# The first layer's selective scan: its order of work around the preparation of the next piece

## The diff under test

Within the scan stage the numbers that place work in the steps are changed. The next piece's step sizes are written into b_ps after step 1 and not after step 4, the softplus parts follow from step 1 on, its logarithm goes into b_ps (a new entry "l" in the list of turns, after the product of step 4) and no longer in place in SBUF, and VectorE's sum, which reads it there, moves to step 4 ahead of the scan (it was in step 10, behind the scan). GpSimd's product with u follows the same number, so it moves from step 10 to step 4. GpSimd's B products are made six steps ahead and not three, their loads are issued six steps ahead and not four, the turned steps are scaled one step earlier, y is added three steps behind and not four, and y is stored in step 3 and not 4. TensorE takes its turns at b_ps ahead of the turn back, and the y sum of a piece's first step waits for that of the second; ScalarE takes its turns ahead of the second half of a scaling.

```diff
--- before.py
+++ after.py
@@ -661,15 +661,16 @@
             S = G * N
             ON_POOL = (1, 7, 12)
             ON_DVE = N - len(ON_POOL) - TURNED
-            FETCH = 4
-            V_AT = 4.5
+            FETCH = 6
+            V_AT = 1.5
+            L_AT = 4.5
             T_AT = 13.5
-            LEAD = 3
-            SOFT_AT = 5
-            SUM_AT = 10
-            KEEP_AT = 4
-            AHEAD = 3
-            LAG = 4
+            LEAD = 4
+            SOFT_AT = 1
+            SUM_AT = 4
+            KEEP_AT = 3
+            AHEAD = 6
+            LAG = 3
 
             def on_pool(s):
                 return s % N in ON_POOL
@@ -687,6 +688,7 @@
             pool_steps = [s for s in range(S) if on_pool(s)]
             turns = sorted([(s, "b", s) for s in dve_steps]
                            + [(N * g + V_AT, "v", g + 1) for g in range(G - 1)]
+                           + [(N * g + L_AT, "l", g + 1) for g in range(G - 1)]
                            + [(N * g + T_AT, "t", g + 1) for g in range(-1, G - 1)])
 
             def turns_between(lo, hi):
@@ -790,11 +792,13 @@
                     def b_ps_free(at):
 
                         if at == 0:
-                            pe.wait_ge(st["v_copied"], 1)
+                            pe.wait_ge(st["delta_done"], 1)
                             return
                         key, what, n = turns[at - 1]
                         if what == "v":
                             pe.wait_ge(st["v_copied"], n + 1)
+                        elif what == "l":
+                            pe.wait_ge(st["delta_done"], n + 1)
                         elif what == "t":
                             pe.wait_ge(st["du_t_kept"], n + 1)
                         else:
@@ -802,6 +806,8 @@
 
                     def take(at):
                         key, what, n = turns[at]
+                        if what == "l":
+                            return
                         b_ps_free(at)
                         if what == "v":
                             delta_rows(n)
@@ -826,11 +832,14 @@
                     for at in turns_between(-N, 1):
                         take(at)
                     for s in range(S + LAG):
+                        for at in turns_between(s + 1, s + 2):
+                            take(at)
                         if s + 1 < S and on_turn(s + 1):
                             turn_back(s + 1)
-                        for at in turns_between(s + 1, s + 2):
-                            take(at)
-                        if s >= LAG:
+                        n = (s - LAG) % N
+                        if s >= LAG and n == 1:
+                            sum_y(s - LAG - 1)
+                        if s >= LAG and n != 0:
                             sum_y(s - LAG)
 
                 @block.scalar
@@ -855,11 +864,13 @@
                            .then_inc(st["exp_done"], 1)
 
                     def soft_ln(g):
+
                         act.wait_ge(st["exp_done"], g + 1)
-                        act.activation(delta[:, g % 2, :], delta[:, g % 2, :], ACT.Ln, bias=1.0)\
-                           .then_inc(st["ln_done"], 1)
-
-                    soft = (soft_abs, soft_exp, soft_ln)
+                        if g >= 1:
+                            act.wait_ge(st["dbu_done"], dve_until[N * (g - 1) + int(L_AT)])
+                        act.activation(flat(b_ps), delta[:, g % 2, :], ACT.Ln, bias=1.0).then_inc(st["ln_done"], 1)
+
+                    soft = (soft_abs, soft_exp)
 
                     def decay(s):
                         g, n = s // N, s % N
@@ -897,12 +908,14 @@
                         key, what, n = turns[at]
                         if what == "v":
                             copy_v(n)
+                        elif what == "l":
+                            soft_ln(n)
                         elif what == "t":
                             keep_du_t(n)
 
                     act.preload_act_table_set(TABLES)
                     copy_v(0)
-                    for f in soft:
+                    for f in (*soft, soft_ln):
                         f(0)
                     decay(0)
                     for at in turns_between(-N, 1):
@@ -932,7 +945,7 @@
                 def _(dve):
                     def soft_sum(g):
                         dve.wait_ge(st["ln_done"], g + 1)
-                        dve.scalar_tensor_tensor(delta[:, g % 2, :], du[:, g % 2, :], 0.0, delta[:, g % 2, :],
+                        dve.scalar_tensor_tensor(delta[:, g % 2, :], du[:, g % 2, :], 0.0, flat(b_ps),
                                                  ALU.max, ALU.add).then_inc(st["delta_done"], 1)
 
                     def times_b(s):
@@ -966,6 +979,8 @@
                             times_b(s + 1)
                         if n == KEEP_AT and g >= 1:
                             keep_y(g - 1)
+                        if g + 1 < G and n == SUM_AT:
+                            soft_sum(g + 1)
                         dve.wait_ge(st["da_done"], s + 1)
                         if on_pool(s):
                             dve.wait_ge(st["dbu_pool_done"], pool_until[s])
@@ -983,8 +998,6 @@
                                                ordered(dbu_of(s), g),
                                                0.0 if first else carry[:, n:n + 1], ALU.mult, ALU.add)\
                            .then_inc(st["scan_done"], 1)
-                        if g + 1 < G and n == SUM_AT:
-                            soft_sum(g + 1)
                     keep_y(G - 1)
 
                 @block.gpsimd
```

## The computation

```python
delta = jax.nn.softplus(jnp.einsum('bkrl,kdr->bkdl', dts, dt_w) + dt_b[None, :, :, None])
A = -jnp.exp(A_logs).reshape(K, DI, N)
...
def step(h, inp):
    u_t, d_t, B_t, C_t = inp
    dA = jnp.exp(d_t[..., None] * A)
    h = dA * h + (d_t * u_t)[..., None] * B_t[:, :, None, :]
    return (h, jnp.einsum('bkdn,bkn->bkd', h, C_t))
_, ys = lax.scan(step, h0, (uT, dT, BT, CT))
return jnp.moveaxis(ys, 0, -1) + Dp[None, :, :, None] * u
```

## The kernel as it stood

| what | value |
|---|---|
| time, median of 3 runs | 12693.5 us (12686.48 to 12695.29) |
| profiled execution, its own time | 12688.98 us |
| its span | 12687.3 us |
| busy share of the span: TensorE, VectorE, ScalarE, GpSimd | 78%, 69%, 50%, 57% |
| mean granted TensorE clock | 0.899 of full speed |

### Its profile

How to read it: one execution, slowest core, us unless ns; L and a number is a source line. 1 busy time by engine, 2 the same in 40 slices (tenths; PEclk the granted TensorE clock), 3 DMA queues, 4 the chain that set the end, 5 groups by cost and what they waited for, 6 DMA issues and landing times. The chain is left out here.

```text
span 12687.3 us, 126991 instructions
## 1 busy us (share of the span) xinstructions
PE 9885.8 (78%) x40424; PEld 5091.9 (40%) x40424; DVE 8781.1 (69%) x6806; ACT 6301.7 (50%) x12188; POOL 7239.8 (57%) x3732
## 2 busy tenths in 40 slices
PE   6777776777777677777767777767788989897997
PEld 3333333333333333333323333333233333336997
DVE  5886887688688688768858868875566658572112
ACT  4665664566566366556636656656534333340000
POOL 3884885588488288768828848860045637460000
PEclk8998998899899889889979989988889989898998
DMA  3553553455455355445535545540032323221001
GB/s 119 186 187 135 187 188 133 155 188 184 139 185 187 105 184 186 161 161 186 183 108 186 185 140 185 187 161 18 22 93 78 101 85 95 87 82 42 2 1 54
DMA packets 519463, 1665.83 MB, mean 131 GB/s; under 512 B 72976, under 2 KB 110832, under 8 KB 517368
## 3 DMA queue, kind: packets, MB, share of 16 engines
q1 hardware_dynamic: 463448, 1505.83, 34.7%
q0 software_dynamic: 55296, 151.07, 4.0%
HBM read 1542.11 MB, written 114.31 MB: 131 GB/s over the span
## 5 line engine op out<-in xcount | busy, mean ns | idle before, releaser
L1010 POOL TENSOR_TENSOR s_prod<-s_hs,s_cs 128x1024 f32<-128x1024 f32 x2048 | 4796.3, 2360 | 950.6 <-PE p_banks L821 696.0
L821 PE MATMUL p_banks<-s_prod,s_ident 128*128 128x512 f32 x8192 | 3903.0, 613 | 14.9 <-DVE s_pad_y L954 5.1
L871 ACT ACTIVATE p_banks<-s_work,s_a_neg 128x1024 f32<-128x1024 f32 x1408 | 1570.5, 1115 | 1627.0 <-DVE s_hs L982 1611.4
L821 PEld LDWEIGHTS p_banks<-s_prod,s_ident 128*128 128x128 f32 x8192 | 1605.3, 200 | 1657.6 <-issue 1503.4
L1697 POOL DMA_INDIRECT s_corners<-corner_table,s_index x1152 | 1178.7, 1023 | 1727.1 <-issue 1199.0
L982 DVE TENSOR_TENSOR_SCAN s_hs<-p_banks,s_carry,s_dbu 128x1024 f32<-128x1024 f32 x768 | 1778.7, 2333 | 0.1
L945 DVE TENSOR_TENSOR s_dbu<-s_work,p_banks 128x1024 f32<-128x1024 f32 x1024 | 1228.9, 1200 | 740.9 <-PE p_banks L767 740.8
L893 ACT ACTIVATE s_gate<-s_gate,s_b_cols 128x128 f32<-128x128 f32 x5120 | 1616.3, 386 | 0.3
L1002 POOL TENSOR_TENSOR s_dbu_pool<-s_dbu_pool,s_work 128x1024 f32<-128x1024 f32 x384 | 1021.5, 2660 | 767.7 <-DVE s_work L961 767.7
L785 PE MATMUL p_banks<-s_ident,s_gate 128*128 128x128 f32 x5120 | 758.7, 296 | 783.4 <-ACT s_gate L893 559.9
L785 PEld LDWEIGHTS p_banks<-s_ident,s_gate 128*128 128x128 f32 x5120 | 632.9, 153 | 1255.0 <-ACT s_gate L893 846.1
(11 more groups left out here) (256 smaller groups left out, 12414.2 us busy)
## 6 DMA issues: line engine op xcount, KB each, us to landing
s_cs<-bc_rows SPq DMA_DIRECT2D x2048, 512.0 KB, 3.9
s_dbu_pool<-bc_rows SPq DMA_DIRECT2D x384, 512.0 KB, 4.8
s_split<-bc_parts SPq DMA_DIRECT2D x384, 64.0 KB, 3.3
s_x<-x_after_layer SPq DMA_DIRECT2D x48, 512.0 KB, 5.8
s_corners<-corner_table,s_index POOLq DMA_INDIRECT x1152
corner_table<-s_corners SPq DMA_DIRECT2D x8, 2178.0 KB
s_u<-x SPq DMA_DIRECT2D x32, 512.0 KB, 5.9
gate_kept<-s_gate SPq DMA_DIRECT2D x32, 512.0 KB, 2.6
```

The source lines that it names most:

```text
L821: last = pe.matmul(y_ps[:, j, :], ident[:, :], prod[:, s % PROD_BUFS, half_of(j)], start=(n == 0), stop=(n == N - 1))
L871: act.activation(decay_of(s), delta[:, g % 2, :], ACT.Exp, scale=a_neg[:, k * N + n:k * N + n + 1]).then_inc(st["da_done"], 1)
L1010: pool.tensor_tensor(prod[:, s % PROD_BUFS, :], hs[:, s % 3, :], cs[:, s % C_BUFS, :], ALU.mult)\
```

## On the chip

Change in run time: -4.2%.

The changed kernel takes 12150.93 us (median of 4 runs, 12149.57 to 12153.8), against 12689.99 us for the kernel before: a ratio of 0.9575, 95% interval 0.9559 to 0.9592. That is 539 us less, or 539/128 = 4.2 us for each of the 128 pieces of the scan. The profiled execution's span is 12147.9 us.

A forecast was written before the change was run, and what follows sets the result against it. The prediction took VectorE and GpSimd as the scan's bound: a floor of 47.3 us a piece plus 2 us of waits, so a gain of 5.1 us x 128 is 650 us, giving 12040 us, range 11890 to 12300.

The forecast's parts named there:

- VectorE and GpSimd bound the scan: Scan stage: these two engines are the bound, busy 430.7 and 434.4 of 500 us, each waiting for the other.
- The stall at TensorE's turn (transpose) of the product with u goes: Turn behind step 13: one stall per piece, TensorE standing 5.4 us and VectorE then idling 5.2 us, goes.
- The wait ahead of storing y goes, because y is summed a step earlier: Store of y: a wait of about 1.5 us should go, also because a B product stands ahead of the store.
- Nothing to speak of is added or removed: Whole change: hardly any work is added or removed.
- the floor that the forecast took: Scan piece: GpSimd's busy time of 47.3 us a piece, a gain of at most 7.1 us, or 910 us over 128 pieces.
- Two microseconds of waits remain, around the turn in steps 12 to 14: TensorE's turn, its copy, the next B row and step 14's turn back are close together; 2 us of waits left.
- stalls in b_ps between steps 1 and 6: Way to end slower: two new 3 us stalls against one of 5.2 us removed, 12795 us; slower by over 0.2% 0.07.

## Review

### Why the prediction was right, and where its sizes were off

The forecast was 12040 us, between 11890 and 12300, and faster; 12150.9 us was measured. (A piece is 16 steps of the scan over 1024 positions; the kernel has 128 of them.)

*VectorE and GpSimd bound the scan.* This held. After the change they are busy 471 and 462 of 500 us in the scan stage, and most of what the runs gained or lost is idle time of these two; the exceptions are single instructions of theirs that took longer beside each other.

*The stall at TensorE's turn (transpose) of the product with u goes.* This held, and it is the main cause of the result. Before, TensorE stood 5.4 us a piece at that turn and VectorE behind it 5.2 us; after, VectorE waits 0.5 us a piece (5.4 before) for B rows, the rows of B that TensorE spreads into PSUM for it. Moving only the next piece's preparation forward in the kernel before took 731 us off (11957.9 us); putting only GpSimd's product with u back to step 10 in that kernel gave some 680 to 690 us of it back (12639.6 us, on a chip where the kernel before took 8 us less). In the changed kernel the same step back costs only 110 us (12261.3 us), because its other moves also shorten the stall, and what is left of it takes the place of other waits. Once the y sums of steps 0 and 1 are put ahead of the B row of step 6, it costs 131 us, with TensorE standing 2.7 us and the transposes at full speed. How the gain divides between the early product and the other moves was not separated.

*The wait ahead of storing y goes, because y is summed a step earlier.* The wait went (1.5 us a piece before, none after), but the reason was not needed: it also went with the preparation moved alone and y still summed four steps behind.

*Nothing to speak of is added or removed.* Nearly: GpSimd's B product fell from 2681 to 2378 ns, since in the kernel before one of three in a piece ran beside the softplus sum with both inputs in SBUF (3.35 us for one beside a sum of 1.36 us). Over three B products that is 0.9 us of the 1.1 us by which GpSimd's busy time fell, from 47.3 to 461.5/10 = 46.15 us a piece, below the floor that the forecast took.

*Two microseconds of waits remain, around the turn in steps 12 to 14.* This was the mis-sized term, and the wrong place. GpSimd waits 3.85 us a piece, so that 46.15 + 3.85 = 50.0 us a piece stand against a forecast of 49.3. That the time came so near is partly luck: the floor was 1.1 us too high and the waits 1.85 us too low, and the two errors partly cancel. The place is the B row of step 6: the logarithm occupies the PSUM tile b_ps until the softplus sum has read it, TensorE stands there 55.4/10 = 5.5 us a piece, and the y sum of step 0, which the change itself holds back until behind that row, releases GpSimd too late. With the y sums of steps 0 and 1 put ahead of that row, and nothing else, the kernel took 11777.8 us, 373 us less. The forecast had named stalls in b_ps between steps 1 and 6 only as the way to end slower, with two of 3 us; one came, which reached VectorE as part of 2.9 us of idle time a piece. The preparation moved alone, without the logarithm in PSUM and the new orders, is 193 us faster than the whole change.

### What to carry to other kernels

When engines work in strict order, read a stall as a chain: who held the last link, and what stood ahead of it in that engine's program; moving one small product forward was worth some 680 to 690 us here. A tile that is lent to one more user also makes all of its later users wait, and whatever stands behind them in the same engine's order: put work that is ready (here the y sums) ahead of the instruction that waits. A part of a change should be priced in the kernel without the other parts as well, since the same step back cost some 680 to 690 us in one and 110 us in the other.

### What the runs showed of the hardware

A VectorE sum with both inputs in SBUF and a GpSimd product hold each other up, and the order of their starts decides who pays. In the kernel before the sum came ahead of a B product, which took 3.35 us in place of 2.36. With the preparation alone moved it came ahead of a product with C, which took 3.24 us. With the logarithm back in SBUF in the changed kernel the sum came second and took 3861 ns in place of 1198. The Trainium skill states this on the page "SBUF — State Buffer", section "SBUF: two separate sides", as an exclusive lock on a shared port pair, taken by whichever instruction starts first. These traces agree that the order decides. But the sum that came second was held through two GpSimd products, the second of which started after it: it issued at 652.41, and the products ended at about 653.3 and 655.62; where the page has the blocked instruction wait for the first to finish, the measurement decides. It is not always so: in the kernel before, a sum issued at 612.89, while a product with C ran until 613.17, still went ahead of the next GpSimd product. Why was not tested.

A stall can cost TensorE more than its own length. Behind the changed kernel's new stall, of 5.61 us, the granted clock fell (windows view; the clock is the third figure from the end):

```profile
652.00:658.00 6.00, 5.88 (x22) 2.58 (x20) 6.00 (x4) 6.00 (x14) 6.00 (x3) 1.00 0.82 298
658.00:664.00 6.00, 0.39 (x2) 0.12 (x2) 6.00 (x6) 4.47 (x8) 6.00 (x4) 0.84 0.71 246
664.00:670.00 6.00, 6.00 (x16) 3.52 (x16) 6.00 (x4) 4.08 (x11) 2.10 (x2) 0.59 0.48 176
670.00:676.00 6.00, 6.00 (x22) 3.10 (x21) 4.90 (x3) 4.51 (x11) 6.00 (x3) 1.00 0.28 87
```

After TensorE had stood 5.61 us, a B row took 1.03 us and a turn back 1.92 us, against 0.60 and 1.04 us ten microseconds later at a clock of 1.00: nearly double, as between the levels of 1.2 and 2.4 GHz. Behind the 2.71 us stand of the run with the late product and the y sums first, the eight transposes took 1.06 us and the clock stayed at 1.00:

```profile
621.00:625.00 4.00, 4.00 (x23) 2.76 (x23) 2.80 (x2) 3.02 (x4) 4.00 (x2) 1.00 0.27 97
```
